# Spreading inverse denominators: two selected bf16 products per unit before, one product of 96 rows per unit after

### What does this kernel compute?

```python
# inside the linear attention; b=32 images, s=3136 tokens, h=16 heads, d=32
q = jax.nn.elu(q) + 1.0
k = jax.nn.elu(k) + 1.0
q_cos, q_sin = (q * cos, q * sin)
k_cos, k_sin = (k * cos, k * sin)
kv_cos = jnp.einsum('bshx,bshz->bhxz', k_cos, v)
kv_sin = jnp.einsum('bshx,bshz->bhxz', k_sin, v)
qkv = jnp.einsum('bshx,bhxz->bshz', q_cos, kv_cos) + jnp.einsum('bshx,bhxz->bshz', q_sin, kv_sin)
denom = 1.0 / (jnp.einsum('bshd,bhd->bsh', q_cos, k_cos.sum(axis=1)) + jnp.einsum('bshd,bhd->bsh', q_sin, k_sin.sum(axis=1)) + 1e-05)
o = qkv * denom[..., None]
return o.reshape(b, s, h * d) @ dense_w.T + dense_b
```

### What does the change do?

The inverse denominators are worked on for two groups at a time (`pair`). A new selector `pairsel` makes, by one f32 product for a pair, 96 rows: three times the same 32 sums (2 groups x 16 heads). ACT takes Ln and Exp for each pair, on 96 rows. DVE makes from the three copies the high, middle and low bf16 part, in four instructions for a pair. A spread unit is then one product of 96 rows by `headsel`, which is now `[96, CHUNKS, 2, 128]`. The second pair's sums have a fill of their own in bank 1. The three tables of the merged order have new numbers.

```diff
+SPLIT_ROWS = 3 * 32
         elif s[0] == "denom":
-            f.append((3, ("ds", s[1])))
+            f += [(3, ("ds", s[1], 0)), (1, ("ds", s[1], 1))]
...
-AFTER_PE = (4, 1, 0, 1, 0, 2, 1, 0, 0, 3, 2, 2, 2, 1, 1, 2, 1, 0, 3, 1, 4, 2, 0, 3, 0, 2, 1, 3, 0, 0, 2, 2, 2, 4, 1,
...
+AFTER_PE = (2, 2, 1, 4, 0, 0, 0, 0, 0, 2, 1, 1, 5, 1, 1, 2, 0, 0, 2, 1, 2, 1, 2, 2, 0, 2, 0, 1, 1, 1, 2, 2, 2, 2, 0,
...
-AFTER_ACT = (4, 0, 0, 0, 2, 0, 0, 0, 0, 0, 11, 0, 1, 1, 1, 1, 0, 2, 2, 2, 3, 3, 1, 0, 2, 2, 2, 1, 1, 0, 2, 1, 7, 0, 4,
...
+AFTER_ACT = (1, 3, 0, 2, 0, 0, 3, 1, 0, 2, 2, 3, 1, 1, 1, 0, 0, 2, 1, 3, 1, 0, 3, 0, 2, 1, 0, 2, 1, 3, 1, 0, 3, 0, 0,
...
-AFTER_DVE = (3, 0, 0, 5, 0, 0, 0, 1, 0, 3, 3, 0, 2, 0, 3, 1, 0, 2, 2, 4, 2, 2, 0, 0, 2, 2, 0, 0, 2, 3, 0, 1, 9, 0, 0,
...
+AFTER_DVE = (0, 5, 1, 1, 1, 0, 0, 1, 0, 2, 2, 2, 2, 0, 2, 0, 1, 2, 1, 0, 5, 0, 1, 0, 2, 0, 2, 0, 0, 4, 0, 0, 0, 9, 0,
...
-        ra, rb = lxparts[:, 0, 0:HALF], lxparts[:, 1, 0:HALF]
-        dt_, rd = lrs[:, 0, :], lrs[:, 1, :]
+        dt_ = lrs[:, 0, :]
+        rd = [lrs[0:SPLIT_ROWS, 1 - pair, :] for pair in range(2)]
+        rparts = [lxparts[0:SPLIT_ROWS, pair, 0:HALF] for pair in range(2)]
...
-        headsel = sb("headsel", [128, BLOCKS * 128], BF16)
+        headsel = sb("headsel", [SPLIT_ROWS, CHUNKS, 2, 128], BF16)
+        pairsel = sb("pairsel", [128, 2, SPLIT_ROWS])
...
                 elif kind == "denom":        # PE
                     j = s[1]
-                    bank = l_claim(pe, n, ("ds", j))
                     pe.wait_ge(dt_ready, nth(n, 2, j))
-                    mm(bank[:, 0:HALF], C("pairsum"), dt_).then_inc(l_fill(("ds", j)), 1)
+                    for pair in range(2):
+                        bank = l_claim(pe, n, ("ds", j, pair))
+                        mm(bank[0:SPLIT_ROWS, 0:HALF], pairsel[:, pair, :], dt_).then_inc(l_fill(("ds", j, pair)), 1)
                 elif kind == "spread":
                     _, j, u = s
                     if u < BLOCKS:
-                        if u == 0:
-                            pe.wait_ge(rsplit_ready, nth(n, 2, j))
+                        c, g = u // GROUPS, u % GROUPS
+                        if c == 0 and g % 2 == 0:
+                            pe.wait_ge(rsplit_ready, nth(n, 4, 2 * j + g // 2))
                         bank = l_claim(pe, n, ("bc", j, u))
-                        select = headsel[:, u * 128:(u + 1) * 128]
-                        mm(bank[:, 0:HALF], select, ra, stop=False)
-                        mm(bank[:, 0:HALF], select, rb, start=False).then_inc(l_fill(("bc", j, u)), 1)
+                        mm(bank[:, 0:HALF], headsel[:, c, g % 2, :], rparts[g // 2]).then_inc(l_fill(("bc", j, u)), 1)
...
                 elif kind == "denom":        # ACT
-                    bank = l_filled(act, n, ("ds", j))
-                    nc.scalar.activation(rd, bank[:, 0:HALF], ACT.Ln, bias=C("eps")).then_inc(lnd_ready, 1)
-                    act.wait_ge(lnd_ready, nth(n, 2, j))
-                    nc.scalar.activation(rd, rd, ACT.Exp, scale=-1.0).then_inc(r_ready, 1)
+                    for pair in range(2):
+                        bank = l_filled(act, n, ("ds", j, pair))
+                        nc.scalar.activation(rd[pair], bank[0:SPLIT_ROWS, 0:HALF], ACT.Ln, bias=C("eps", SPLIT_ROWS)).then_inc(lnd_ready, 1)
+                        act.wait_ge(lnd_ready, nth(n, 4, 2 * j + pair))
+                        nc.scalar.activation(rd[pair], rd[pair], ACT.Exp, scale=-1.0).then_inc(r_ready, 1)
...
                 elif part == 11:             # DVE, once, beside the first image
-                    V.tensor_copy(headsel[:, :], headsel_raw)
+                    V.memset(pairsel[:, :, :], 0.0)
+                    for part in range(PARTS):
+                        rows = slice(32 * part, 32 * part + 32)
+                        step(V.tensor_scalar(headsel[rows, :, 1, :], headsel_raw[rows, :, part, :], C("second")[rows, :], None, ALU.mult))
+                        V.tensor_tensor(headsel[rows, :, 0, :], headsel_raw[rows, :, part, :], headsel[rows, :, 1, :], ALU.subtract)
+                    for g in range(GROUPS):
+                        rows, at = slice(32 * g, 32 * g + 32), 32 * g
+                        V.tensor_copy(pairsel[rows, g // 2, :].rearrange("p (i s) -> p i s", s=32)[:, :, 16 * (g % 2):16 * (g % 2) + 16],
+                                      C("pairsum")[rows, at:at + 16].unsqueeze(1).broadcast_to([32, PARTS, 16]))
...
                 elif kind == "rparts":       # DVE
-                    dve.wait_ge(r_ready, nth(n, 2, j))
-                    V.tensor_scalar(ra, rd, C("second"), None, ALU.mult).then_inc(rsplit_step, 1)
-                    dve.wait_ge(rsplit_step, nth(n, 8, 4 * j))
-                    V.tensor_tensor(rd, rd, ra, ALU.subtract).then_inc(rsplit_step, 1)
-                    dve.wait_ge(rsplit_step, nth(n, 8, 4 * j + 1))
-                    V.tensor_copy(ra, rd).then_inc(rsplit_step, 1)
-                    dve.wait_ge(rsplit_step, nth(n, 8, 4 * j + 2))
-                    V.tensor_tensor(rd, rd, ra, ALU.subtract).then_inc(rsplit_step, 1)
-                    dve.wait_ge(rsplit_step, nth(n, 8, 4 * j + 3))
-                    V.tensor_scalar(rb, rd, C("second"), None, ALU.mult).then_inc(rsplit_ready, 1)
+                    for pair in range(2):
+                        full, part, k = rd[pair], rparts[pair], 3 * (2 * j + pair)
+                        dve.wait_ge(r_ready, nth(n, 4, 2 * j + pair))
+                        V.tensor_copy(part, full).then_inc(rsplit_step, 1)
+                        dve.wait_ge(rsplit_step, nth(n, 12, k))
+                        V.tensor_tensor(full[0:64, :], full[0:64, :], part[0:64, :], ALU.subtract).then_inc(rsplit_step, 1)
+                        dve.wait_ge(rsplit_step, nth(n, 12, k + 1))
+                        V.tensor_copy(part[0:64, :], full[0:64, :]).then_inc(rsplit_step, 1)
+                        dve.wait_ge(rsplit_step, nth(n, 12, k + 2))
+                        V.tensor_tensor(part[0:32, :], full[0:32, :], part[0:32, :], ALU.subtract).then_inc(rsplit_ready, 1)
```

More of the change, by code:

```diff
@@ L267, in linear_fills @@
     return f
-AFTER_PE = (4, 1, 0, 1, 0, 2, 1, 0, 0, 3, 2, 2, 2, 1, 1, 2, 1, 0, 3, 1, 4, 2, 0, 3, 0, 2, 1, 3, 0, 0, 2, 2, 2, 4, 1,
-            2, 1, 0, 1, 1, 2, 0, 0, 2, 2, 4, 4, 3, 2, 1, 0, 0, 1, 3, 2, 2, 2, 3, 1, 4, 0, 2, 1, 2, 5, 2, 3, 2, 3, 1,
-            1, 2, 0, 2, 0, 0, 3, 1, 0, 2, 0, 0, 0, 1, 1, 3, 5, 3, 9, 3, 0, 0, 0)
-AFTER_ACT = (4, 0, 0, 0, 2, 0, 0, 0, 0, 0, 11, 0, 1, 1, 1, 1, 0, 2, 2, 2, 3, 3, 1, 0, 2, 2, 2, 1, 1, 0, 2, 1, 7, 0, 4,
-             0, 0, 0, 0, 1, 2, 0, 0, 1, 4, 1, 0, 0, 2, 0, 3, 0, 1, 13, 1, 0, 5, 1, 2, 2, 0, 6, 0, 0, 11, 0, 0, 0, 2,
-             0, 3, 1, 2, 0, 2, 0, 0, 0, 1, 2, 5, 0, 0, 8, 1, 1, 1, 3, 4, 5, 0, 0, 0)
-AFTER_DVE = (3, 0, 0, 5, 0, 0, 0, 1, 0, 3, 3, 0, 2, 0, 3, 1, 0, 2, 2, 4, 2, 2, 0, 0, 2, 2, 0, 0, 2, 3, 0, 1, 9, 0, 0,
-             1, 0, 0, 0, 3, 3, 0, 0, 3, 5, 2, 2, 2, 0, 4, 1, 1, 0, 3, 1, 3, 2, 1, 3, 0, 4, 2, 1, 4, 0, 4, 4, 2, 2, 2,
-             2, 1, 1, 0, 2, 1, 1, 0, 1, 0, 1, 1, 1, 2, 1, 1, 6, 1, 2, 11, 0, 0, 0)
+AFTER_PE = (2, 2, 1, 4, 0, 0, 0, 0, 0, 2, 1, 1, 5, 1, 1, 2, 0, 0, 2, 1, 2, 1, 2, 2, 0, 2, 0, 1, 1, 1, 2, 2, 2, 2, 0,
+            4, 1, 3, 3, 0, 2, 1, 1, 4, 4, 4, 2, 1, 2, 1, 0, 1, 0, 3, 2, 2, 1, 5, 3, 0, 2, 1, 1, 1, 4, 3, 4, 1, 3, 0,
+            3, 2, 0, 4, 0, 0, 3, 0, 1, 0, 0, 0, 1, 0, 1, 4, 4, 0, 12, 3, 0, 0, 0)
+AFTER_ACT = (1, 3, 0, 2, 0, 0, 3, 1, 0, 2, 2, 3, 1, 1, 1, 0, 0, 2, 1, 3, 1, 0, 3, 0, 2, 1, 0, 2, 1, 3, 1, 0, 3, 0, 0,
+             5, 6, 0, 2, 2, 2, 3, 0, 0, 1, 1, 0, 4, 0, 0, 4, 0, 6, 3, 2, 0, 0, 11, 0, 2, 0, 9, 1, 0, 1, 0, 0, 1, 0, 0,
+             7, 0, 4, 0, 2, 1, 0, 1, 1, 1, 0, 2, 0, 6, 13, 0, 0, 0, 0, 6, 0, 0, 0)
+AFTER_DVE = (0, 5, 1, 1, 1, 0, 0, 1, 0, 2, 2, 2, 2, 0, 2, 0, 1, 2, 1, 0, 5, 0, 1, 0, 2, 0, 2, 0, 0, 4, 0, 0, 0, 9, 0,
+             4, 2, 7, 0, 0, 0, 0, 0, 5, 8, 0, 0, 2, 0, 0, 4, 1, 0, 3, 1, 3, 3, 3, 3, 2, 1, 0, 1, 5, 4, 4, 0, 1, 2, 2,
+             2, 3, 0, 0, 1, 1, 0, 0, 0, 2, 1, 1, 5, 0, 1, 12, 0, 1, 3, 3, 0, 0, 0)
 def merged_steps(after=AFTER_PE):
@@ L380, in build @@
         w_raw = scratch[:, 2 * FEAT:4 * FEAT].rearrange("p (k f) -> p k f", k=2)
-        headsel_raw = scratch[:, raw_w:raw_w + BLOCKS * 128]
+        headsel_raw = scratch[:, raw_w:raw_w + BLOCKS * 128].rearrange("p (c g k) -> p c g k", c=CHUNKS, g=GROUPS)
         expsel_raw = scratch[0:GATE_ROWS, raw_w + BLOCKS * 128:raw_w + raw_c]
@@ L452, in build @@
             l_read[("d", j)] = (dt_ready, 2, j)
-            l_read[("ds", j)] = (lnd_ready, 2, j)
+            for pair in range(2):
+                l_read[("ds", j, pair)] = (lnd_ready, 4, 2 * j + pair)
             for gp in range(2):
```

### What does the profiler show before the change?

The page is one execution under the profiler, slowest core; times in us unless marked ns, Lnnn a source line. Parts: engine busy times, 40 slices in busy tenths (PEclk is TensorE's granted clock), DMA queues, the critical chain, the costliest instruction groups (busy, mean ns, idle before and its releaser), DMA issues.

```text
span 6641.9 us, 137404 instructions
## 1 busy us (share of the span) xinstructions
PE 6013.4 (91%) x57524; PEld 3096.6 (47%) x57524; DVE 4612.0 (69%) x9657; ACT 3477.9 (52%) x6721; POOL 411.7 (6%) x164
## 2 busy tenths in 40 slices
PE   7999999998999999999999999999999999999996
PEld 4444444444444444444444444444444444444442
DVE  4667677677677676776766776777767767767765
ACT  3555455555555554555545555555555455555552
POOL 0000000000000000000000000000000000000000
PEclk7999999999999999999999999999999999999998
DMA  1000000000000000000000000000000000000000
GB/s 48 8 23 23 22 13 13 23 23 23 16 14 18 23 23 21 13 13 23 23 23 16 17 15 23 23 23 11 14 23 23 23 17 17 13 23 23 21 12 21
DMA packets 93112, 131.13 MB, mean 20 GB/s; under 512 B 22092, under 2 KB 75468, under 8 KB 91992
## 3 DMA queue, kind: packets, MB, share of 16 engines
q1 hardware_dynamic: 92504, 122.34, 7.4%
HBM read 19.48 MB, written 12.85 MB: 5 GB/s over the span
## 4 chain that ended last, share of the span: by engine, by line
PE 73%; DVE 20%; ACT 5%; issue 2%; DMA 0%; SPq 0%; DVEq 0%; ACTq 0%
PE lbank L604 36%; PE wbank L604 30%; PE wbank L705 6%; DVE pr L1202 3%; DVE mx L1200 2%; DVE qf L1281 2%; DVE vbd L1189 2%; DVE qf L1317 2%; ACT pts L972 1%; ACT xw L947 1%; DVE xl L1215 1%; DVE lrs L1234 1%; DVE lxparts L1238 1%; ACT lrs L997 1%; ACT lrs L999 1%
## 5 line engine op out<-in xcount | busy, mean ns | idle before, releaser
L1291 DVE TENSOR_TENSOR qf<-qf,lbank 128x392 f32<-128x392 f32 x1024 | 537.5, 559 | 403.8 <-PE lbank L604 394.5
L972 ACT ACTIVATE pts<-wbank 98x392 f32<-98x392 f32 x1024 | 508.0, 496 | 483.6 <-PE wbank L705 479.5
L1002 ACT ACTIVATE ex<-lbank,cst 112x512 f32<-112x512 f32 x896 | 582.3, 684 | 327.3 <-PE lbank L604 327.3
L1051 POOL TENSOR_TENSOR kbd<-ks,cst 128x1568 f32<-128x1568 f32 x128 | 359.0, 2826 | 5972.1 <-DVE ks L1181 5972.1
L1009 ACT ACTIVATE ex<-lbank,cst 128x392 f32<-128x392 f32 x1024 | 557.4, 585 | 323.0 <-PE lbank L604 323.0
L1200 DVE TENSOR_REDUCE mx<-wbank 113x8 f32<-113x392 f32 x1024 | 573.5, 560 | 204.9 <-PE wbank L604 200.8
L1267 DVE SCALAR_TENSOR_TENSOR kf<-ex,lbank 112x512 f32<-112x512 f32 x896 | 578.4, 683 | 196.7 <-ACT ex L1002 195.4
L969 ACT ACTIVATE pr<-pr 113x392 f32<-113x392 f32 x1024 | 539.5, 527 | 316.5 <-DVE pr L1202 313.0
L604 PE MATMUL wbank<-xh,wts 128*128 128x392 f32 x1536 | 571.2, 512 | 101.7 <-DVE xh L1172 72.4
L705 PE MATMUL wbank<-cst,pr 113*98 113x113 f32 x4096 | 608.4, 272 | 46.0 <-ACT pts L972 42.9
L1281 DVE SCALAR_TENSOR_TENSOR qf<-ex,lbank 128x392 f32<-128x392 f32 x1024 | 527.6, 558 | 128.0 <-ACT ex L1009 124.8
(11 more groups left out here) (161 smaller groups left out, 9181.8 us busy)
## 6 DMA issues: line engine op xcount, KB each, us to landing
qf<-lxh SPq DMA_DIRECT2D x512, 98.0 KB, 2.2
xsa<-lxparts SPq DMA_DIRECT2D x512, 49.0 KB, 1.9
xin<-x_dram SPq DMA_DIRECT2D x32, 392.0 KB, 4.5
xsb<-lxparts SPq DMA_DIRECT2D x256, 49.0 KB, 1.9
out_dram<-yo SPq DMA_DIRECT2D x32, 392.0 KB, 3.2
qf<-weights_dram SPq DMA_DIRECT2D x1, 1600.0 KB, 6.3
qf<-consts_dram SPq DMA_DIRECT2D x1, 1536.0 KB, 12.5
cst<-consts_dram SPq DMA_DIRECT2D x1, 1434.0 KB, 9.3
```

What stands on the lines that cost most here:

```text
L972: nc.scalar.activation(pts[:, (u - 2) % PTS_SLOTS, :, :, :].rearrange("p a b (m q) -> p (a b) m q", m=2), bank[0:2 * WTOK, :].rearrange("p ...
L1002: nc.scalar.activation(ex[0:TILE, s[1] % 3, :], bank[0:TILE, :], ACT.Exp, bias=C("minus1", TILE)).then_inc(e_ready, 1)
L1051: nc.gpsimd.tensor_tensor(kbd[:, j, :, :, :], ks[:, j, :].rearrange("p (w q) -> p w q", q=WTOK).unsqueeze(2).broadcast_to(wide), C("headma ...
L1291: V.tensor_tensor(qf[:, u, :], qf[:, u, :], bank[:, 0:HALF], ALU.mult).then_inc(qn_ready, 1)
```

### How long did it take before?

| | |
|---|---|
| median of three runs | 6645.31 us |
| profiled execution, its own time | 6643.68 us |
| its span in the trace | 6641.9 us |
| PE busy | 6013.4 us (91%) |
| PE weight loads (beside PE) | 3096.6 us (47%) |
| DVE busy | 4612.0 us (69%) |
| ACT busy | 3477.9 us (52%) |
| granted TensorE clock, mean | 0.974 of full speed |
| products `lbank<-lxparts,headsel` 128x392 bf16 | 2048 records, 453.2 us busy |
| DVE products `qf<-qf,lbank` of the spread | 1024, mean 559 ns; idle before them 403.8 us, 394.5 of it until a PE product ended |

### What was expected?

TensorE was taken to bound most of the kernel (73% of the chain). Removed products (-110 us counted) and added VectorE (18 us) and ScalarE (4 us) work gave about -90 us, tables another 15: -105 us, 6540 us, range 6485 to 6605.

### Faster or slower?

Slower: a run takes 1.4% more time than it did.

The kernel after takes 6733.28 us (median of four runs, 6725.51 to 6763.21), against 6646.69 us of before (now the median of four runs as well): slower, ratio 1.0137, 95% interval 1.0104 to 1.017. The profiled execution has a span of 6723.7 us, 81.8 us more than before.

A forecast was written before the change was run, and what follows sets the result against it.

The forecast's parts named there:

- The sum: Whole kernel: removed TensorE products against added work on three engines, about -90 us, or -105 us with the new tables.
- the forecast gain: Whole kernel: the change was to save 105 us, 15 us of it from the new tables, reaching 6540 us.
- The step on the removed products: TensorE, spread units: 1024 bf16 products removed at 0.17 us each, 174 us; 0.85 of the net 130 us counted, 110 us.
- VectorE comes close behind it in the spread: Spread: VectorE at 0.56 us a unit keeps TensorE's removed work from counting in full, some 0.85 of 130 us.
- The terms for added work: Additions: TensorE f32 products +45 us, VectorE +88 us counted as 18, ScalarE +71 us counted as 4.
- DVE's extra: VectorE, split: five instructions become eight, +1.4 us a half, +88 us, counted about a fifth, 18 us.
- ACT's: ScalarE: a second Ln and Exp, 0.58 + 0.53 us, 64 times, +71 us, counted a twentieth, 4 us.
- 45 + 18 + 4 = 67 us: Added work: 45 us of f32 products on TensorE, 18 us counted for VectorE, 4 us counted for ScalarE.
- The step on the tables: Merged order: new tables, laid for the new durations, may return some 15 us of waits.
- The strongest way to the other side: Ahead of first spread's VectorE product: longer ScalarE and VectorE way uncovered, 160 us, loses the 130 us; about 6675 us; slower 0.05.

### Why was the prediction wrong?

The prediction was 6540 us, faster by 1.6%; the kernel became slower by 1.4%.

**The main cause: TensorE ran more of the time at 1.2 GHz.** The sum priced every product at the full clock and took the granted clock as it was. It fell from 0.974 to 0.952, from 342 to 644 us at the low level. It falls mostly at the end of the window scores, where PE has thin products with waits of 0.59, 0.68 and 1.3 us between them, and comes back only after the projection and the products behind it; the 24 records of the projection then take 5.87 us instead of 3.22. Eight filler products put into the 1.3 us wait of the kernel after brought it from 6733 to 6660 us and the low time of an image from 14.0 to 5.3 us; so 73 of the 87 us lost come back by filling one wait. At that point the clock is 0.975, before's level, and the kernel is 14 us slower than the kernel before: the clock made it slower, but it did not hide the forecast gain, which is a second failure, told below. Even the kernel before paid for this: with 15 filler products an image it took 6607.9 us instead of 6641.7 beside it. The Trainium skill, in "TensorE: Matmul & The Clock Gate", Part 1 (The HAM clock gate), says that the array's clock is at half rate unless the engine's recent activity releases it. The traces agree: the two levels are 1.00 and 0.50, and filler alone moved the granted clock from 0.952 to 0.975.

**Each part of the change does this by itself.** The new arithmetic with the old tables took 6725.5 us at clock 0.948, and the old arithmetic with the new tables 6761.6 us at 0.956. Issuing each spread product twice left the clock at 0.953, so the amount of work in the spread doesn't decide the sum. It does matter in one place: in the kernel after the clock falls inside the spread, right behind a wait of 1.90 us, in 12 of 27 images; with each product issued twice it does so in 3, with the old arithmetic in none, under either set of tables. Those falls are 2.0 of the 14.0 us of low time of an image. In the kernel before and in the kernel after, the waits and products just ahead of the projection are the same, and in one image the clock falls and in the next it doesn't. What else in the course of an image tips it was not found, and stays open.

**The step on the removed products was too large.** The prediction took the 1024 removed products at 0.17 us each, 174 us, and counted 0.85 of what was left after the added products. Putting the products back into the kernel after cost 101 us at an equal clock, 0.10 us each. The prediction read 0.17 us from four products in a row, and the four did run so; but the next pair of spread products cannot start until DVE has multiplied the earlier ones, 0.56 us a unit, and that pace did not change. PE's wait for this multiplication grew from 8.9 to 106.2 us over the kernel; with the old arithmetic under the new tables it is 19.6 us, with the new arithmetic under the old tables 40.2 us, so it takes both. About half of the 73 us between 174 and 101 is this wait, which fell to 69.6 us with the products put back. The prediction named it ("VectorE comes close behind it in the spread") and then took 15% off for it, where the measured discount was 42% (101 of 174). At full clock an image has 3.5 us less work on PE and is 0.6 us shorter, 201.2 to 200.6 us.

**The terms for added work held as busy time.** DVE's extra was forecast at 88 us and is 84.8 us: fewer partitions cost the same (0.558 us on 64, 0.554 us on 32, 0.568 us on 128). ACT's was forecast at 71 us and is 57.2 us by busy time; the second f32 product has two records of 0.49 us as its fellow had. Under the new tables the whole arithmetic is worth 28 us, with low times of 598 and 644 us. If the products are worth 101 us, some 60 to 70 us are left for the additions, which the prediction had at 45 + 18 + 4 = 67 us; this is a remainder, as no run has the additions alone.

**The step on the tables had the wrong sign.** I gave them 15 us of returned waits, from no row at all. With the old arithmetic they cost 115 us, 256 us more at the low clock among it; with the new one 8 us.

**The strongest way to the other side came in part.** It put a loss down to the longer way of the denominators through ACT and DVE, 6675 us. PE's waits for the last of the split instructions went down, from 48.3 to 5.1 us, since the first pair's products no longer wait for the whole split. But DVE then works on the second pair's split, 1.9 us, before it multiplies what PE has made, and PE waits for the bank: 33 waits of 1.90 us. All idle time of PE ahead of the spread products grew from 55.7 to 109.2 us, which is a part of the gain given back; no run took this wait away by itself. It doesn't explain the slower time, as an image at full clock is still 0.6 us shorter.

So of the 81.8 us that the span grew: if all images gained the 0.6 us of the undisturbed ones, that is 17 us over 31; the low clock, in the middle images, the first ones and the last together, took about 100 us (the difference of the two; 302 us more at the low level, at 0.3 us for each, as before's images with 13.7 us of it show, 205.1 against 201.2 us, gives 91). The forecast was a gain of 105 us and the outcome a loss of 87 us: of these 192 us about 100 are the clock and about 90 the gain that even the images at full clock don't show.

### What carries over to other kernels?

Before counting what a shorter PE stream saves, look at the granted clock and at where it falls: if it is below 1 in the middle of a kernel, find the thin stretch ahead of the fall, since any change elsewhere can make the fall more frequent, and filler products in one wait there can be worth more than the change. Price a removed product by what waits behind it, not by its share in a burst: here the reader of the bank on DVE, with a longer split in front of its work, set part of the pace, and 0.17 us of product was worth 0.10. Numbers found for one schedule are part of it; judge arithmetic and schedule apart, in all four combinations, at an equal clock.

### What of the hardware was not expected

- No wait longer than 1.3 us stood ahead of the falls at the end of the window scores (0.59, 0.68 and 1.3 us, with thin products between them), and the clock then stayed at half while PE was busy without a gap, as in the 5.87 us of the projection. In the kernel after, the clock also fell right behind single waits of 1.90 us in the spread, in 12 of 27 images and not in the others.
- The same instructions with the same waits were followed by a fall in one image and not in the next: of 27 images before, ten had no low stretch, ten had 13.7 us, the others 3.4 or 6.8 us.
- Adding work made the kernel faster: 15 bf16 products an image took the kernel before from 6641.7 us (beside it on that chip) to 6607.9 us.
